# Twice the buffers in an expert layer, and another order of work in an attention

### What is the reference?

```python
# block 0, experts: 64 experts, 8 chosen for each token, 128 slots for each expert
buf = jnp.zeros((E, CAP, H), x.dtype).at[flat_e, p].add(x[rows] * valid[:, None])
g = jnp.einsum('ech,ehi->eci', buf, w_gate)
u = jnp.einsum('ech,ehi->eci', buf, w_up)
y = jnp.einsum('eci,eih->ech', jax.nn.silu(g) * u, w_down)
y_tok = y[flat_e, p] * (topk_w.reshape(-1) * valid)[:, None]
...
# block 1, attention: 16 heads, keys and queries through latents of 64 and 96
scores = (jnp.einsum('bhqd,bkhd->bhqk', q_nope, k_nope) + jnp.einsum('bhqr,bkr->bhqk', q_rope, k_rope)) * scale
good = (k_ids <= qs) & (k_ids >= qs - LOOKBACK)
scores = jnp.where(good[:, None, :, :], scores, NEG)
attn = jax.nn.softmax(scores, axis=-1)
out = jnp.einsum('bhqk,bkhd->bqhd', attn, v).reshape(b, lq, H * HD)
return out @ W_o
```

### What does the change do?

`NX` goes from 4 to 8, and the small work on the combination weights, done for one tile of tokens every four experts, is indexed anew so that it keeps that pace. In the attention, the score products leave TensorE's `front` and become `products`; a step now runs the queries, the turned probabilities, the score products of the next tile, the weighing of the values, and only then turns the next tile's scores. ScalarE's order follows: `back` is split in two, and the copies of the turned probabilities go ahead of those of the raw scores. VectorE now does the whole expert sum of a tile (`combine`) before the scores, where it was split around them.

```diff
--- before.py
+++ after.py
@@ -1152,7 +1152,7 @@
             link(dve.tensor_copy(slot_ids[:], up[:, 0, 0:E0]))
 
 
-NX = 4
+NX = 8
 
 
 def expert(e):
@@ -1358,12 +1358,12 @@
                 inner(e)
                 if e.after(1):
                     weigh(e.plus(-1))
-                tile = e.half
-                if e.par == 0:
+                tile = e.half * 2 + e.par // 4
+                if e.par % 4 == 0:
                     own_slots(tile, tile if e.after(1) else None)
-                if e.par == 1:
+                if e.par % 4 == 1:
                     own_weights(tile, tile + 1)
-                if e.par == 2:
+                if e.par % 4 == 2:
                     pick_weights(tile, tile + 1)
 
             expert_steps(dve, step)
@@ -1709,6 +1709,8 @@
                     for j in range(4):
                         mm = pe.matmul(pb[f % 2][:, j, :], wqr[:, 4 * f + j, :], qc[:], start=True, stop=True)
                     mm.then_inc(qr_mm, 1)
+
+            def products(tl):
                 held.wait_ge(k_in[tl.par], tl.half * 32 + 32)
                 if tl.after(1):
                     held.wait_ge(sT_done, tl.times(2, 0))
@@ -1769,8 +1771,10 @@
                     front(tl.plus(1))
                 turn_probs(tl)
                 if ahead:
+                    products(tl.plus(1))
+                weigh(tl)
+                if ahead:
                     turn_scores(tl.plus(1))
-                weigh(tl)
                 if ahead2:
                     turn_x(tl.plus(2))
                 project_out(tl, range(0, HP // 2))
@@ -1781,6 +1785,7 @@
             turn_x(Tile(0, 0))
             latent(Tile(0, 0))
             front(Tile(0, 0))
+            products(Tile(0, 0))
             turn_scores(Tile(0, 0))
             turn_x(Tile(0, 1))
             latent(Tile(0, 1))
@@ -1829,12 +1834,14 @@
                         act.wait_ge(p_done, tl.times(2, f - 1))
                     act.activation(e[:, pairs], s[:, pairs], ACT.Exp, scale=float(HD1 + R1) ** -0.5).then_inc(exp_done, 1)
 
-            def back(tl):
+            def turned_probs(tl):
                 for f in range(2):
                     act.wait_ge(pT_mm, tl.times(2, f + 1))
                     if f == 0 and tl.after(1):
                         act.wait_ge(u_mm, tl.times(2, 0))
                     act.copy(pT[:, 4 * f:4 * f + 4, :], pd[f][:]).then_inc(pT_done, 1)
+
+            def weighed(tl):
                 for b in range(2):
                     act.wait_ge(u_mm, tl.times(2, b + 1))
                     if b == 0 and tl.after(1):
@@ -1848,9 +1855,10 @@
                     queries(tl.plus(1))
                 if ahead2:
                     deviation(tl.plus(2))
+                turned_probs(tl)
                 if ahead:
                     raw_scores(tl.plus(1))
-                back(tl)
+                weighed(tl)
                 if ahead2:
                     turned_x(tl.plus(2))
                     latent(tl.plus(2))
@@ -2017,12 +2025,9 @@
                 if tl.before(2):
                     normalise(tl.plus(2))
                 if tl.before(3):
-                    combine(tl.plus(3), range(0, 4))
+                    combine(tl.plus(3), range(K0))
                 if tl.before(1):
                     scores(tl.plus(1))
-                if tl.before(3):
-                    combine(tl.plus(3), range(4, K0))
-                if tl.before(1):
                     sums(tl.plus(1))
                 add(tl)
```

### What did one profiled run look like?

How to read it: one execution, slowest core, us unless ns; L and a number is a source line. 1 busy time by engine, 2 the same in 40 slices (tenths; PEclk the granted TensorE clock), 3 DMA queues, 4 the chain that set the end, 5 groups by cost and what they waited for, 6 DMA issues and landing times. The chain is left out here.

```text
span 1202.8 us, 22508 instructions
## 1 busy us (share of the span) xinstructions
PE 986.5 (82%) x6744; PEld 620.2 (52%) x6744; DVE 701.7 (58%) x1581; ACT 457.6 (38%) x864; POOL 452.7 (38%) x591
## 2 busy tenths in 40 slices
PE   1588888888886778488862779999999598999998
PEld 1244444444435335377752557776677373375567
DVE  5477788878844865555555567777776434212210
ACT  1056666666664222133320335554554322201100
POOL 0645454545300101367738577777762100000000
PEclk9589999999997865699995889999999867999999
DMA  4601101010002022399983533444430000000001
GB/s 134 228 20 29 34 21 36 18 36 23 16 20 79 19 87 56 92 289 277 281 238 101 195 87 91 87 90 81 87 69 12 0 1 1 1 17 1 18 1 35
DMA packets 80395, 90.41 MB, mean 75 GB/s; under 512 B 20284, under 2 KB 73301, under 8 KB 79861
## 3 DMA queue, kind: packets, MB, share of 16 engines
q1 hardware_dynamic: 57493, 51.95, 13.8%
q0 software_dynamic: 9216, 25.18, 9.5%
q10 hardware_dynamic: 13632, 12.59, 3.1%
HBM read 67.85 MB, written 19.47 MB: 73 GB/s over the span
## 5 line engine op out<-in xcount | busy, mean ns | idle before, releaser
L714 DVE TENSOR_REDUCE a_top<-a_mx 128x2 f32<-128x512 f32 x256 | 170.3, 684 | 45.2 <-PE a_mx L480 43.5
L634 ACT ACTIVATE a_prob<-a_sc 128x512 f32<-128x512 f32 x256 | 151.5, 602 | 100.7 <-PE a_sc L489 100.1
L1881 POOL DMA_INDIRECT b_rows<-d_y,b_ix x128 | 134.8, 1053 | 52.6 <-issue 36.9
L489 PE MATMUL a_sc<-a_qkT 50*128 50x256 bf16 x512 | 95.6, 279 | 15.4 <-DVE a_top L714 13.1
L480 PE MATMUL a_mx<-a_qkT 48*128 48x256 bf16 x512 | 98.8, 286 | 10.8 <-DVE a_qkT L706 8.3
L2110 PE MATMUL f_ph<-f_xT,constants 128*128 128x512 f32 x208 | 105.4, 640 | 0.8 <-ACT f_hT L2165 0.8
L2127 PE MATMUL f_po<-constants,f_hT 128*128 128x256 f32 x416 | 90.9, 379 | 0.0
L2165 ACT ACTIVATE f_hT<-f_ph 128x512 f32<-128x512 f32 x52 | 30.9, 597 | 150.1 <-PE f_ph L2110 150.1
L2127 PEld LDWEIGHTS f_po<-constants,f_hT 128*128 128x128 f32 x416 | 78.4, 189 | 12.0 <-issue 0.7
L542 PE MATMUL a_pv<-a_prob,a_va 128*32 128x256 f32 x1024 | 80.0, 397 | 2.3 <-ACT a_prob L634 0.8
L1710 PE MATMUL b_pb<-b_qc,constants 96*128 96x128 f32 x512 | 71.4, 298 | 9.8 <-DVE b_qr L1982 6.0
(11 more groups left out here) (264 smaller groups left out, 1919.7 us busy)
## 6 DMA issues: line engine op xcount, KB each, us to landing
e_gu<-in_gu SPq DMA_DIRECT2D x64, 176.0 KB
d_y<-e_y ACTq DMA_DIRECT2D x64, 128.0 KB
e_dn<-in_dn SPq DMA_DIRECT2D x64, 88.0 KB
constants<-in_w SPq DMA_DIRECT2D x2, 1664.0 KB
ln_x<-in_x SPq DMA_DIRECT2D x4, 512.0 KB
a_xn<-x_all SPq DMA_DIRECT2D x16, 128.0 KB
a_cx<-in_ctx SPq DMA_DIRECT2D x16, 128.0 KB
constants<-in_wo SPq DMA_DIRECT2D x1, 2048.0 KB
```

The lines of the kernel that those rows point to most:

```text
L489: mm = pe.matmul(sc[h % 2][:, c, :], t[rows, 1, h // 2, c, :], t[rows, 0, h // 2, :, :], start=True, stop=True)
L634: act.activation(prob[h % NPROB][:], sc[h % 2][:], ACT.Exp, scale=float(HD0) ** -0.5).then_inc(exp_done, 1)
L714: dve.tensor_reduce(top[tl.par][:, h // 2, h % 2, :], mx[h % 2][:], AX.X, ALU.max).then_inc(max_done, 1)
L1881: pool.indirect_dma_start(rows[tl.par][:, k, :], None, y_in, bass.IndirectOffsetOnAxis(ap=ix[tl.par][:, k:k + 1], axis=0), bounds_check=NO ...
```

### How fast was the old version?

| | before |
|---|---|
| median of 3 runs | 1206.06 us (1204.51 to 1209.91) |
| profiled execution | 1204.67 us |
| its span | 1202.8 us |
| TensorE matmul busy | 986.5 us (82%) |
| VectorE busy | 701.7 us (58%) |
| ScalarE busy | 457.6 us (38%) |
| GpSimd busy | 452.7 us (38%) |
| mean DMA rate | 75 GB/s |

### Faster or slower?

Faster: a run takes 2.5% less time than it did.

The changed kernel takes 1177.38 us (median of 4 runs, 1173.52 to 1180.19), against 1207.62 us (4 runs) before on the same chip: a ratio of 0.9749, 95% interval 0.9708 to 0.979. The profiled execution took 1173.52 us, with a span of 1171.7 us.

A forecast was written before the change was run, and what follows sets the result against it. The prediction took the DMA engines, 0.92 busy, to bound the expert layer and TensorE the second attention's tile. 1206 us less 3 us less 7 us gave 1196 us, between 1186 and 1207 us.

The forecast's parts named there:

- the first term of the sum: First expert layer: eight buffers take 3 us off, by loading four more experts at the start; 9 us at most.
- The whole sum: Whole kernel: 1206 us less 3 us for the expert layer less 7 us for the second attention, so 1196 us.
- The second attention: Second attention: new order fills TensorE's 0.78 us wait per tile; 0.5 us gained in each of about 14 tiles, 7 us.
- the slack of 4.7 us: Second attention: probabilities ready at 794.62 us, used at 799.29 us; later scores and earlier use were to spend this slack.
- the time that came back: Second attention: with the slack spent, some 0.3 us of wait in each tile, leaving 0.5 us gained of 0.8 us.
- The rival: Second attention: chain on VectorE and GpSimd outlasts TensorE's tile; 17.4 us a tile, 1210 us; no chance of its own given.

### Why was the prediction right in direction and too small?

**The main cause of the result.** The first expert layer was held by the number of transfers allowed in flight, not by what the DMA engines can carry. Eight experts in flight took that layer from 130.6 to 109.4 us, 21.2 of the 30 us gained. The buffer that held it most is the smallest: the ids, the list of the 128 rows that one gather fetches, which have `NX` buffers like the rest. With only the ids put back to four buffers the kernel took 1205.75 us, as long as before; with eight for tokens and ids alone it took 1189.04 us; with eight for weights and results alone 1204.82 us; with eight for everything, and the attention left as before the change, 1183.5 us. Two limits stood one behind the other. First came the gathers: at most three were under way, since GpSimd may overwrite ids only when the gather that read them has landed (4.7 us after its issue, and about 1 us more until the next gather starts, so about 1.9 us per expert). The token buffers were not this limit, since in the trace of before each had been turned at least 1.1 us before the gather that overwrites it. Then came the weight loads, and at the end of the layer the stores: with eight for tokens and ids alone TensorE waited for weights, and with only the results put back to four the layer took 115.1 us. The weights' share is read from these waits, and no run had the weights alone at four. With all of it lifted, TensorE sets the pace, at 1.5 us per expert. Whether the ids alone, with the tokens left at four, would have lifted the first limit was not tried.

**The step that failed** is the first term of the sum. It took a busy share of the DMA engines for a limit on their rate: engines busy for 0.92 of the time "can hardly move them more than some per cent faster". So it took 3 us off, for an earlier start of the loads, and called 9 us the most. Measured were 21.2 us, and in a steady stretch the rate rose by 23%, from 283 to 348 GB/s, at a share of 1.04. The start that was to bring the gain came no sooner: the first result was copied 13.9 us after the first ids, where it had been 11.4 us. The whole sum took off 10 us, and 30 us were measured. The share rose with the rate and passed 1, so it was no measure of what was left. The sign of the real limit was in the profile of before: TensorE waited 14.7 us for gathered tokens, while GpSimd, which issues the gathers, stood idle for 27.6 us ahead of them (10.9 us after the change). The prediction named the first wait and did not ask what held GpSimd.

The Trainium skill, on the page DMA: Bandwidth & Descriptors, section Specifications, gives 435 GB/s as the ceiling of the fabric between the DMA engines and SBUF, and about 358 GB/s as the limit of HBM, the memory outside the core, for one core. By these 283 GB/s was 65% of the one and 79% of the other, and the trace agrees that it was not the end: 348 GB/s was reached by the changed kernel. The same page, section Anatomy of one DMA — SWDGE (gpsimd) path, has a transfer issued by GpSimd cost about 2.0 us plus its bytes at 436 GB/s, an estimate of 2.3 us for the 128 KB of a gather here; the trace of before shows 4.1 to 5.1 us under this load, and the measurement decides. By that estimate three gathers in flight would have been enough, one in less than 1.5 us.

**The second attention**, foreseen at 7 us, gave 6.0 us between the two spans. Other executions put it at 4 to 10 us: from the last expert result to the end, two kernels with the old order took 577.1 and 577.3 us, and five with the new order 567.5 to 572.7 us. So this term of the sum was about right in size. It is made up otherwise than foreseen. The wait of 0.78 us before the output projection went, as said. The scores, exponentials and probabilities that pass over VectorE, ScalarE and GpSimd took up the slack of 4.7 us, as said: in one tile the probabilities are ready at 768.60 us and used, half by half, from 768.51 us. But the time that came back, foreseen at 0.3 us before the probabilities, was not there. It came at the rotated queries, up to 0.72 us in a tile: later scores make later exponentials, ScalarE copies the next tile's queries only after them, and TensorE waits for that copy. So a middle tile gained 0.33 us (16.89 to 16.56 us) and not 0.5 us. Two of the last tiles gained 1.0 us each: by then the last expert rows have been gathered, and TensorE no longer waits before the rotated queries. That the total came near 7 us owes something to these tiles, which the prediction did not tell apart.

**The rival**, that scores, subtraction, gathers and division become one chain longer than TensorE's tile, did not come about in the changed kernel. Without the third part of the change it does: with VectorE's expert sum split around the scores as before, in TensorE's new order, TensorE waits for VectorE's rotated queries (1.32 us in one tile), a middle tile took 17.7 us on the mean and the kernel 1190.35 us, 13 us more than with the sum moved ahead.

### What carries over to other kernels?

When a stage waits for transfers, count how many may be under way and divide the time to landing by that number, before reading the DMA share as a limit, and count every buffer on the way, the smallest too: here 4.8 us and about 1 us until the next gather, over three gathers, gave the 1.9 us per expert, and a list of ids of 4 bytes in each partition bounded them. Where several buffers share one depth, raise them together and take back one at a time, since raising one alone may show only the next limit. A wait removed on an engine that is busy nearly all the time can come back elsewhere, as up to 0.72 us of 0.78 us in a tile did here, if the engines that feed it have no slack left.

### What did the runs show of the hardware?

- The DMA engines moved 348 to 350 GB/s in a steady stretch at a share of 1.04, where 283 GB/s had shown 0.92. The share grew by 13% and the rate by 23%.
- In the kernel before, a gather of 128 rows of 1 KB landed 4.7 us after its issue (median; 4.1 to 5.1 us) with weight loads and stores running beside it.
- The profile can name the wrong releaser for a wait: with eight token buffers, and ids at four, it still named TensorE's turning for 9.4 us of GpSimd's waiting.
